# Scattering rows for the experts as sorted units of four rows

## What was changed

Each chunk's 768 pairs (token, expert) are sorted by expert into units of four rows, every expert padded to whole units inside the chunk: 240 units, cut into two halves of 120. TensorE counts pairs per expert (`place_mat16`), picks for each slot the pair that belongs there (`pick`, one 65 x 480 f16 matmul a half), VectorE turns that into a one-hot matrix (`picks`), and four f32 matmuls a half (`sort`) move the rows of xn2 into sorted order in PSUM. ScalarE copies them to x_sorted, and GpSimd scatters 120 units of 2 KB at once, 8 scatters a sequence. The gathers of the combine stay as they are.

Since units are padded per chunk, a group of four needs up to 46 quads and a group of two 31 (40 and 28 before): 384 quads in all, 336 before. Rounds hold 16 slots in place of 8 and up to 12 quads, 16 in the last rounds; x_dram and y_dram have three buffers in place of two, all of x_dram zeroed at the start. The weight ring goes from 4 to 3 and one PSUM bank of the expert output is shared with the transposed rows. The copy of the transposed rows and the last step of the layer norm move from VectorE to ScalarE. The second half of a sequence goes through one PSUM bank (ps_c) in place of two. Its core:

```diff
+UNIT = 4
+UNITS = (P * TOP_K + EXPERTS * (UNIT - 1)) // UNIT
+HALF = UNITS // 2
+HALVES = 2 * CHUNKS
+BLOCK_UNITS = P // UNIT
 QUAD = 4
 PAIRS = QUAD // 2
-QUADS = [-(-(n * SEQ_LEN * TOP_K // P + EXPERTS - 1) // QUAD) for n in GROUPS]
+QUADS = [-(-(n * CHUNKS * UNITS // BLOCK_UNITS + EXPERTS - 1) // QUAD) for n in GROUPS]
 QUAD0 = [sum(QUADS[:g]) for g in range(len(GROUPS) + 1)]
 MAX_BLOCKS = max(QUADS) * QUAD
 BLOCK_COLS = -(-MAX_BLOCKS // P)
+SPARE_UNIT = MAX_BLOCKS * BLOCK_UNITS
+X_UNITS = SPARE_UNIT + max(GROUPS) * CHUNKS * UNITS
 CODE = float(2 ** 20 + 1)
-
-SLOTS = 8
-XN_RING, RES_RING, YG_RING = 8, 16, 8
-X_RING, W_RING, Y_RING = 3, 4, 4
-PER_ROUND = 10
+CHOSEN = 2048
+
+SLOTS = 16
+XN_RING, RES_RING, YG_RING, XS_RING, IDX_RING = 5, 14, 6, 4, 16
+X_RING, W_RING, Y_RING = 3, 3, 4
+PER_ROUND, PER_ROUND_LATE = 12, 16
+BUFS = 3
...
-            if g < 2 or ticks >= QUAD0[g - 1]:
+            if g < BUFS or ticks >= QUAD0[g - BUFS + 1]:
                 d = [next_d]
         q = []
-        while len(q) < PER_ROUND and next_q < QUAD0[-1]:
+        while len(q) < (PER_ROUND if t <= SEQS else PER_ROUND_LATE) and next_q < QUAD0[-1]:
             g = max(k for k in range(len(GROUPS)) if QUAD0[k] <= next_q)
-            if sent <= LAST_OF[g] or (g >= 2 and got <= LAST_OF[g - 2]):
+            if sent <= LAST_OF[g] or (g >= BUFS and got <= LAST_OF[g - BUFS]):
...
+        from_lo = sb("from_lo", [EXPERTS + 1, UNITS * CHUNKS], F16)
+        unit_of = sb("unit_of", [EXPERTS + 1, XN_RING, CHUNKS, UNITS], F16)
+        pair_at = sb("pair_at", [EXPERTS + 1, XN_RING, SEQ_LEN], F16)
...
+        picks = sb("picks", [P, 2, HALF * UNIT])
+        x_sorted = sb("x_sorted", [HALF, XS_RING, UNIT * P])
...
-        ps_y = [pb(f"ps_y{h}", [P, QUAD * P]) for h in range(2)]
+        ps_y0 = pb("ps_y0", [P, QUAD * P])
+        ps_y = [ps_y0, ps_x]
@@ SyncE
-            for par in range(2):
-                sp.dma_start(x_dram[par].rearrange("(p r) d -> p (r d)", p=P).rearrange(
-                    "p (a n) -> p a n", n=Y_RING * QUAD * P),
-                    zeros[:, None, :].to_broadcast([P, MAX_BLOCKS // (Y_RING * QUAD), Y_RING * QUAD * P])
+            for par in range(BUFS):
+                sp.dma_start(x_dram[par][0:SPARE_UNIT, :].rearrange("(p r) d -> p (r d)", p=P).rearrange(
+                    "p (a n) -> p a n", n=QUAD * P),
+                    zeros[:, None, 0:QUAD * P].to_broadcast([P, MAX_BLOCKS // QUAD, QUAD * P])
                 ).then_inc(s_zeroed, 16)
...
-                src = x_dram[g % 2][n * QUAD * P:(n + 1) * QUAD * P, :].rearrange("(j p) d -> p j d", p=P)
+                src = x_dram[g % BUFS][n * QUAD * BLOCK_UNITS:(n + 1) * QUAD * BLOCK_UNITS, :].rearrange(
+                    "u (i d) -> (u i) d", d=P).rearrange("(j p) d -> p j d", p=P)
                 sp.dma_start(x_rows[:, q % X_RING, :, :], src).then_inc(s_x_load[q % X_RING], 16)
@@ GpSimd
+            def send(s, h):
+                g = GROUP_OF[s]
+                n = s * HALVES + h
+                if h == 0:
+                    if s == FIRST[g] and g >= BUFS:
+                        loads_of_x(g - BUFS, pool)
                     if s == 0:
-                        pool.wait_ge(s_ids, n + 1)
-                    for c in range(CHUNKS):
-                        at = s * CHUNKS + c
-                        pool.indirect_dma_start(gath[:, s % 2, n, c, :], None, emb[n],
-                                                bass.IndirectOffsetOnAxis(ap=ids[:, n, at:at + 1], axis=0)
-                                                ).then_inc(s_gath[s % 2][n], 16)
-
-            def send(s):
+                        pool.wait_ge(s_zeroed, 16 * BUFS)
+                    pool.wait_ge(s_target, s + 1)
+                pool.wait_ge(s_sorted, n + 1)
+                pool.indirect_dma_start(x_dram[g % BUFS], bass.IndirectOffsetOnAxis(ap=target_u[:, s % 2, h:h + 1], axis=0),
+                                        x_sorted[:, n % XS_RING, :], None).then_inc(s_sent[n % XS_RING], 16)
+
+            def fetch(s, h):
...
             for t in range(ROUNDS):
-                if t + 1 < SEQS:
-                    embed(t + 1)
-                for s in dispatch[t]:
-                    send(s)
-                for s in combine[t]:
-                    for c in range(CHUNKS):
-                        fetch(s, c)
+                for h in range(HALVES):
+                    if t + 1 < SEQS and h < NGRAMS:
+                        embed(t + 1, h)
+                    for s in dispatch[t]:
+                        send(s, h)
+                    for s in combine[t]:
+                        fetch(s, h)
@@ ScalarE
+            def normal(dst, t, part, done):
+                for c in range(CHUNKS):
+                    last = act.activation(dst[:, c, :], t[:, c, :], ACT.Identity, bias=offset[:, part + c:part + c + 1],
+                                          scale=rstd[:, part + c:part + c + 1])
+                last.then_inc(done, 1)
+
+            def turned(q):
+                act.wait_ge(s_xc_ps, q + 1)
+                act.activation(x_cols[:, q % 2, :], ps_x[:, :], ACT.Copy).then_inc(s_xc, 1)
+
+            def sorted_rows(s, h):
+                n = s * HALVES + h
+                act.wait_ge(s_sorted_ps, n + 1)
+                if n >= XS_RING:
+                    act.wait_ge(s_sent[n % XS_RING], 16 * (n // XS_RING))
+                act.activation(x_sorted[:, n % XS_RING, :], ps_e[0:HALF, :], ACT.Copy).then_inc(s_sorted, 1)
...
+                            for c in range(CHUNKS):
+                                last = act.activation(pair_at[0:EXPERTS, b % XN_RING, c * P:(c + 1) * P],
+                                                      q_sb[:, c * P:(c + 1) * P], ACT.Relu, bias=row_lo[0:EXPERTS, c:c + 1])
+                            last.then_inc(s_pair_at, 1)
@@ VectorE
+                    dve.tensor_scalar(last_i[:, 1, :], last_i[:, 0, :], 11, None, ALU.arith_shift_right)
+                    dve.tensor_scalar(last_i[:, 2, :], last_i[:, 0, :], CHOSEN - 1, None, ALU.bitwise_and)
+                    dve.drain()
+                    dve.scalar_tensor_tensor(out=last_i[:, 0, :], in0=last_i[:, 1, :], scalar=float(UNIT - 1),
+                                             in1=last_i[:, 2, :], op0=ALU.add, op1=ALU.add)
+                    dve.drain()
+                    dve.tensor_scalar(last_i[:, 1, :], last_i[:, 0, :], 2, None, ALU.arith_shift_right)
+                    dve.drain()
+                    dve.tensor_copy(units16[0:EXPERTS, :], last_i[:, 1, :]).then_inc(s_units, 1)
...
+                    for c in range(CHUNKS):
+                        dve.tensor_scalar(from_lo[:, c * UNITS:(c + 1) * UNITS], unit_no[0:EXPERTS + 1, :],
+                                          unit_lo[:, c:c + 1], None, ALU.is_ge)
+                    dve.drain()
+                    for c in range(CHUNKS):
+                        dve.scalar_tensor_tensor(out=unit_of[:, ring, c, :], in0=unit_no[0:EXPERTS + 1, :],
+                                                 scalar=unit_hi[:, c:c + 1], in1=from_lo[:, c * UNITS:(c + 1) * UNITS],
+                                                 op0=ALU.is_lt, op1=ALU.mult)
+                if slot == 15:
...
+            def take_targets(s):
+                dve.wait_ge(s_target_ps, s + 1)
+                dve.tensor_reduce(target[:, :], ps_e[0:HALF, 0:2 * HALVES].rearrange("p (h n) -> p h n", n=2), AX_X, ALU.add)
+                dve.drain()
+                if s >= 2:
+                    for n in range(HALVES * (s - 1) - XS_RING, HALVES * (s - 1)):
+                        dve.wait_ge(s_sent[n % XS_RING], 16 * (n // XS_RING + 1))
+                dve.tensor_tensor(target_u[:, s % 2, :].rearrange("p (c n) -> p c n", n=2),
+                                  target[:, :].rearrange("p (c n) -> p c n", n=2),
+                                  unit_at[0:HALF, None, :].to_broadcast([HALF, CHUNKS, 2]), ALU.add).then_inc(s_target, 1)
+
+            def pick(s, h):
+                n = s * HALVES + h
+                dve.wait_ge(s_picks_ps, n + 1)
+                if n >= 2:
+                    dve.wait_ge(s_sorted_ps, n - 1)
+                at = h % 2 * HALF * UNIT
+                dve.tensor_tensor(picks[:, n % 2, :], ps_d[:, 0:HALF * UNIT], slot_no[:, at:at + HALF * UNIT],
+                                  ALU.is_equal).then_inc(s_picks, 1)
...
-            def turned(q):
-                dve.wait_ge(s_xc_ps, q + 1)
-                dve.tensor_copy(x_cols[:, q % 2, :], ps_x[:, :]).then_inc(s_xc, 1)
@@ TensorE
+                    pe.wait_ge(s_res, s + 1)
                     pe.wait_ge(s_mask, s + 1)
-                    pe.matmul(ps_e[:, 0:CHUNKS * EXPERTS], before16[:, :], mask16[:, :, :], start=True, stop=False)
-                    pe.matmul(ps_e[:, 0:CHUNKS * EXPERTS], ones16[:, :], seen16[:, 0:CHUNKS, :],
...
+            def find_targets(s):
+                ring = s % XN_RING
+                pe.wait_ge(s_target16, s + 1)
```

(114 more changed lines are left out.)

396 lines of the change are left out of this document (241 added, 155 removed).

## What the kernel has to compute

```python
h = tok(x)                       # three n-gram hash embeddings (gathers), projected to 128
h = h + attn(layernorm(h))       # linear attention with decay, per sequence
xf = layernorm(h)
scores = xf @ w_gate.T           # 64 experts
top_vals, top_idx = top_k(scores, 6); expert_weights = softmax(top_vals)
routed = sum over the 6 chosen e: weight_e * (silu(xf @ w1[e].T) * (xf @ w3[e].T)) @ w2[e]
shared = silu(xf @ w_sg.T) * (xf @ w_su.T) @ w_sd.T
out = h + routed + shared
```

## The kernel as it stood

| | |
|---|---|
| time, median of 3 | 2785.97 us (2784.74 to 2790.7) |
| profiled execution | 2792.83 us, span 2791.0 us |
| busy: PE, PEld, DVE, ACT, POOL | 1744.6, 1365.5, 1512.6, 614.8, 1852.1 us |
| granted TensorE clock, mean | 0.761 |
| chain that ended last | POOL 42%, issue 18%, SyncE's queue 16%, PE 10%, DVE 7%, DMA 4% |
| lowering matmuls of a quad (L980), 336 quads | 307.9 us busy |
| embedding gathers (L439), 384 | 366.6 us busy |
| moved by DMA | 511.90 MB, mean 183 GB/s |

### Its profile

The page is one execution under the profiler, slowest core; times in us unless marked ns, Lnnn a source line. Parts: engine busy times, 40 slices in busy tenths (PEclk is TensorE's granted clock), DMA queues, the critical chain, the costliest instruction groups (busy, mean ns, idle before and its releaser), DMA issues.

```text
span 2791.0 us, 48716 instructions
## 1 busy us (share of the span) xinstructions
PE 1744.6 (63%) x13146; PEld 1365.5 (49%) x13146; DVE 1512.6 (54%) x6153; ACT 614.8 (22%) x1394; POOL 1852.1 (66%) x1940
## 2 busy tenths in 40 slices
PE   4665657777677676657665766666665655564650
PEld 3444445556555555445554555545554444443440
DVE  5546555556576665566556665566664324434332
ACT  1221212233222222212222222222221111111110
POOL 6235776555777777777777777777777773777206
PEclk8777768888888887877887887778785666766565
DMA  6201137767777776667675776667677786777662
GB/s 259 113 23 36 51 88 210 206 195 199 215 217 213 208 214 196 190 179 212 195 207 158 217 205 194 187 179 211 186 223 221 225 232 191 227 226 204 192 175 59
DMA packets 632258, 511.90 MB, mean 183 GB/s; under 512 B 65329, under 2 KB 598578, under 8 KB 629426
## 3 DMA queue, kind: packets, MB, share of 16 engines
q1 hardware_dynamic: 570546, 382.84, 47.0%
q0 software_dynamic: 61440, 125.95, 16.2%
HBM read 340.76 MB, written 167.77 MB: 182 GB/s over the span
## 4 chain that ended last, share of the span: by engine, by line
POOL 42%; issue 18%; SPq 16%; PE 10%; DVE 7%; DMA 4%; DVEq 1%; ACT 0%; POOLq 0%; ACTq 0%
POOL x_dram L452 18%; POOL y_got L463 16%; POOL gath L439 8%; SPq L373 7%; SPq L374 6%; DMA x_rows<-x_dram 4%; PE ps_u L970 2%; SPq L367 2%; PE ps_x L833 1%; PE ps_b L871 1%; SPq L384 1%; PE ps_y L980 1%; DVE res L789 1%; PE ps_e L935 1%; DVE xn L649 1%
## 5 line engine op out<-in xcount | busy, mean ns | idle before, releaser
L452 POOL DMA_INDIRECT x_dram<-xn,idx x768 | 749.4, 976 | 375.8 <-issue 231.1
L463 POOL DMA_INDIRECT y_got<-y_dram,idx x768 | 729.9, 950 | 355.4 <-issue 232.3
L833 PE MATMUL ps_x<-ident,x_rows 128*128 128x128 f32 x1344 | 284.5, 350 | 683.5 <-DMA x_rows<-x_dram 455.8
L833 PEld LDWEIGHTS ps_x<-ident,x_rows 128*128 128x128 f32 x1344 | 196.5, 177 | 792.8 <-DMA x_rows<-x_dram 498.4
L970 PE MATMUL ps_u<-x_cols,w_exp 128*64 128x128 f32 x5376 | 512.8, 352 | 0.2 <-DVE hid L802 0.2
L439 POOL DMA_INDIRECT gath<-emb,ids x384 | 366.6, 955 | 192.1 <-issue 115.7
L970 PEld LDWEIGHTS ps_u<-x_cols,w_exp 128*64 128x64 f32 x5376 | 404.9, 179 | 81.5 <-issue 81.5
L497 ACT ACTIVATE gated<-ps_u 128x256 f32<-128x256 f32 x336 | 129.1, 384 | 1318.4 <-PE ps_u L970 1295.5
L798 DVE COPY x_cols<-ps_x 128x512 f32<-128x512 f32 x336 | 231.2, 688 | 326.1 <-PE ps_x L833 323.3
L789 DVE SCALAR_TENSOR_TENSOR res<-y_got,weight,res 128x128 f32<-128x128 f32 x768 | 270.4, 352 | 241.4 <-DMA y_got<-y_dram,idx 179.3
L980 PE MATMUL ps_y<-w_exp,hid 64*128 64x128 f32 x2688 | 307.9, 360 | 2.8 <-DVE hid L802 2.8
(11 more groups left out here) (150 smaller groups left out, 1975.3 us busy)
## 6 DMA issues: line engine op xcount, KB each, us to landing
w_exp<-experts SPq DMA_DIRECT2D x1344, 128.0 KB
x_rows<-x_dram SPq DMA_DIRECT2D x336, 256.0 KB
y_dram<-y_rows SPq DMA_DIRECT2D x336, 256.0 KB
x_dram<-y_rows SPq DMA_DIRECT2D x2, 10240.0 KB, 45.1
x_dram<-xn,idx POOLq DMA_INDIRECT x768
y_got<-y_dram,idx POOLq DMA_INDIRECT x768
out<-res SPq DMA_DIRECT2D x32, 256.0 KB, 3.2
gath<-emb,ids POOLq DMA_INDIRECT x384
```

Source lines behind the costliest of these rows:

```text
L452: pool.indirect_dma_start(x_dram[g % 2], bass.IndirectOffsetOnAxis(ap=idx[:, s, c, k:k + 1], axis=0), xn2[:, s % XN_RING, c, :], None).the ...
L463: pool.indirect_dma_start(y_got[:, r % YG_RING, k, :], None, y_dram[g % 2][0:QUADS[g] * QUAD * P, :], bass.IndirectOffsetOnAxis(ap=idx[:, ...
L833: last = pe.transpose(chunk(dst, c), part, ident[:, :])
```

## Timing with the edit

The kernel now needs 20.1% more time.

The kernel after the change takes 3345.79 us (median of 4, 3338.22 to 3357.74), the one before 2787.38 us in the same comparison: 1.2007 times as long, 95% interval 1.1968 to 1.2045. The profiled execution's span grew from 2791.0 to 3342.5 us.

What follows compares the result with a forecast made beforehand. GpSimd's indirect-DMA issue was taken as the middle's whole limit, with TensorE's 63 us of work a round next. Sum: 2786 - 100 (middle) + 20 (first rounds) - 5 (end) = 2700 us, range 2550 to 2890 us, 8 times in 10.

Steps and rivals of the forecast that it cites:

- GpSimd's issue was the limit of the middle: From 800 to 2200 us, GpSimd's issue of indirect DMAs is the whole limit: 60 a round, about 76 us.
- 100 us off the middle rounds: The 24 middle rounds save about 100 us, at 66 us each where about 70 us was paid on the mean.
- a round of 62 us: From 480 to 780 us, where no combine runs yet, a round took about 62 us, TensorE busy some 45.
- 63 us of work: TensorE's work per steady round: some 45 us before, about 13 for sorting matmuls and picks, 5 for added quads.
- 66 us for a steady round: Time forecast for a middle round after the change, with finer slots filling some idle time.
- 1.5 quads more at some 3.2 us (...), 5 us: TensorE's added quad work per round: 0.82 us transposes, 1.46 raising and 0.92 lowering a quad.
- 32 sorting matmuls a sequence at 0.34 us: TensorE's added sorting per round; with eight picks at an estimated 0.3 us, about 13 us.
- The first rounds: First nine rounds, bound by waits between engines: longer steps and a third buffer to zero, plus 20 us.
- The end: Last 108 quads: DMA near its limit with 14% more traffic, so saved scatters give about minus 5 us.
- The way to slower that I named: DMA and TensorE hold steady rounds at 73 us; first rounds cost 40 more, end 50: about 2950 us; slower 0.36.
- Its DMA half: 384 quads move some 15% more weights and rows, with DMA already at 206 GB/s and 0.73 busy.
- Its TensorE half: TensorE's longer list helps hold the steady round at 73 us.

## Afterwards

### Why the prediction was wrong

Predicted were 2700 us, measured 3346 us, where the kernel before takes 2787. The main cause of the 558 us is what the expert quads (four blocks of 128 rows each) bring with them: 384 of them run in place of 336, and with three weight buffers in place of four SyncE's list issues the loads of their rows late. Putting back the weight ring of four alone took the time from 3346 to 3134 us, putting back 336 quads (at most 10 a round) alone to 3044 us, both to 2953 us: 393 of the 558 us. The two are entangled: the 48 quads cost 302 us with three buffers and 181 us (3134 to 2953) with four. The rest: with both back, leaving out the sorting gave 177 us more (2776 us). The kernel before with a third of its scatters and nothing in their place took 2650 us; of the 126 us between these two, 108 stand after the last quad (186 against 78 us), read from the traces and not tried by itself. So, in this order of putting back, 137 us of relief were bought for 393 + 177 + 126 us. Two other parts of the change were not tried by themselves: the PSUM bank that is now shared, for which TensorE waited 6.4 us of 1000 in the middle, and the copies that moved from VectorE to ScalarE.

- **GpSimd's issue was the limit of the middle, and the change lifts it: right.** Its waits for nothing but issue turn into waits for sorted rows (405 us from 800 to 2200 us). What the relief is worth was about right too: I took 100 us off the middle rounds, and with 16 of 24 scatters left out of the kernel before the whole came to 137 us. I had read a round of 62 us from the stretch in which no rows are gathered back (from one add of a shared expert to the next it is 64.7); with those scatters left out 66.5 us remained.
- **The step that failed: "63 us of work", and "66 us for a steady round".** The round was added up from TensorE's work, and 3 us were left for its waits, as if the added work would fill the idle time. The stretch that the sum started from, 62 us a round with TensorE busy for 45, had 17 us of idle time in each. The kernel after has about as much: its middle rounds (18 to 30) took 83.6 us, TensorE busy 0.81 of them, 67 us, and idle for 16. The work was not far off; the waits were. In the twelve rounds from 1000 to 2000 us TensorE waited 87 us for VectorE's compares (they make the one-hot matrices for the sorting), 61 us for the rows of the quads and 22 us for the targets of the scatters. Over 24 rounds the 17.6 us make some 420 of the 646 us by which the sum was short.
- **Left out: the weight ring of three.** The diff's smaller ring was not a term of the sum. SyncE's list waits in it for a lowering (the second product of an expert, which frees its weights) one quad later, and the row load behind that wait comes too late: among the late quads SyncE waited so for about every second quad (37 times in some 73), and in the middle 147 us of 1000, against 18.5 us with four buffers, where TensorE's wait for rows falls from 61 to 1 us. Putting four back alone is worth 212 us. The store and the row load stand in the same list as the weights, so a wait for one delays all.
- **A quad was priced by its matmuls: "1.5 quads more at some 3.2 us (...), 5 us" a round.** As work that was right: with 336 quads put back TensorE's work fell from 67 to 63 us a round. But the round fell from 83.6 to 74.0 us, for the waits went with the quads, and 12 fewer quads of 6.8 us stood at the end. So the 48 cost 302 us, 6.3 us each, not 48 x 3.2 = 154 us. With the ring of four they cost 181 us, 3.8 us each, for TensorE was then busy 0.84 of the middle: the price by TensorE's work holds only where TensorE is what a quad waits for. The trace before showed it: in the late rounds, with no embedding or attention beside them, a quad took 6.3 us with TensorE busy only 0.60 of the window from 2240 to 2500 us.
- **The sorting was mis-sized, and it did not add where I added it.** I priced 32 sorting matmuls a sequence at 0.34 us, which is the mean record of a transpose (342 ns) or of a raising matmul (the first product of an expert, 341 ns) before. A sorting matmul of f32 leaves two records, and the page of the kernel after has 515.7 us for 32 sequences, 16.1 us each:

```profile
L1205 PE MATMUL ps_e<-xn,picks 128*120 128x128 f32 x2048 | 515.7, 405 | 213.2 <-DVE picks L961 213.1
L1036 PE MATMUL ps_x<-ident,x_rows 128*128 128x128 f32 x1536 | 306.8, 334 | 423.2 <-DMA x_rows<-x_dram 404.4
```

  With the picks (the matmuls that choose a pair for each slot, 50.9 us for 133, 3.1 us a sequence) 19 us, where I had 13. Yet left out alone it gave 91 us, for TensorE then waited for rows; left out behind the other two it gave 177 us. The Trainium skill (TensorE: Matmul & The Clock Gate, Terms) says that trn2 has a transpose mode 4 times faster for FP32; in the trace four transposes took 0.80 us on the mean (306.8 us for 384 quads) and four sorting matmuls 2.01 us (515.7 us for 256 halves), which agrees in kind, at 2.5 times. The record of one form is no price for another.
- **The first rounds: plus 20 us predicted, plus 40 us measured** (first quad at 445 in place of 405 us), from rounds that send rows but run no quads yet, which grew from 41.8 to 52.8 us. Without the sorting they took 45.3 us.
- **The end: minus 5 us predicted, plus 209 us measured** (from the last add of a shared expert to the end, 916.5 against 707.6 us). 108 late quads at 6.81 us in place of 96 at 6.28, and the combines (gathering the results of a sequence) left over: rounds of up to 16 quads finish the quads early, while each round combines one sequence at most. The kernel after from its last quad on, and then the kernel before (engines in the order PE, PEld, DVE, ACT, POOL; then clock, DMA share, GB/s):

```profile
3185.00:3342.00 157.00, 3.01 (x38) 2.21 (x36) 53.47 (x152) 2.36 (x7) 107.82 (x114) 0.52 0.25 69
```

```profile
2713.00:2791.00 78.00, 4.86 (x54) 3.81 (x50) 20.02 (x57) 2.75 (x8) 45.28 (x48) 0.54 0.26 70
```

  GpSimd issues 24 gathers a sequence there and little else runs; in the kernel before, two sequences were left at that point (48 gathers), here nearly five (114).
- **The way to slower that I named** (a busier DMA and TensorE hold the round at 73 us, 2950 us) had the sign. Its DMA half is wrong: the DMA engines were 0.70 to 0.72 busy in the middle, no more than before, and moved more as soon as the ring was four (215 in place of 200 GB/s). Its TensorE half is what remains behind the ring and the quads: with both put back the rounds took 72.5 us and the kernel 2953 us. That this is so near 73 and 2950 us is in part luck, since those figures were for 384 quads and had 50 us for the end where it cost 91.

### What to carry to other kernels

Lifting the limit of the busiest engine is worth only the distance to what stands right behind it; leave the relieved work out for nothing (here 16 of 24 scatters, 137 us) before a replacement is priced. Where a stage is forecast from the work of one engine, carry over the idle time that the trace shows beside that work, 17 us a round here, until something is shown to fill it. Price added iterations of a pipeline by the time from one to the next in the trace, and by the busy time of an engine only where that engine is what they wait for: 6.3 us a quad were measured against 3.2 here, and 3.8 with the wait for the weight buffer gone. A buffer given up to make room belongs in the sum when a queue that runs in order issues other transfers behind the wait for it.

### What was not expected of the hardware

- A scatter of 120 units of 2 KB kept GpSimd as long as one of 128 rows of 512 bytes: 1.016 against 0.976 us, at 3.75 times the bytes. The Trainium skill (DMA: Bandwidth & Descriptors, Issuing engine by pattern) gives GpSimd as the engine for indirect DMAs; in these traces all of them are on its queue, which agrees. So fewer and larger ones are a way to relieve it, at what the sorting costs.
- SyncE's list has a pace of its own: a value load and a weight load take 1.1 us, and the issues of x_rows in the late stretch follow each other at a median of 5.9 to 6.0 us in the kernel before and with the ring of four. With the ring of four that list waited for other engines only some 10 us of the 500 from 2340 to 2840 us, so it was its own issuing that filled it; no run shortened it.
- TensorE's granted clock was higher where the sorting ran: 0.87 on the mean from 1000 to 2000 us in the kernel after (0.81 busy) against 0.80 before (0.66 busy), and 0.78 with the sorting alone left out (0.70 busy). A matmul of the raising took 322 ns in the middle after and 341 ns before, so part of the work added was paid back. The busy share of such a stretch does not give its clock: with 16 scatters left out of the kernel before it was 0.84 in the same stretch at 0.71 busy.
